# Cross-attention: the place in TensorE's order where the normalised x of the second next tile is turned

## What was changed

PE weighs with the first three chunks right after the scores. Then it waits for the third `p_kept`, turns x of tile n+2, and goes on with chunks 3 to 7, and 8 and 9. The condition of the wait inside `weigh` is rewritten so that chunks 3 to 7 do not wait for the third round.

```diff
         ROUNDS = ((0, 4), (4, 8), (8, KC))
+        BETWEEN = 3
...
-                    else:
+                    if chunks[-1] >= ROUNDS[2][0]:
                         pe.wait_ge(p_kept, 3 * n + 3)
...
+                    weigh(n, u, range(BETWEEN))
                     if before_end(n, 2):
                         pe.wait_ge(p_kept, 3 * n + 3)
                         turn_inner(n + 2, u)
-                    weigh(n, u, range(ROUNDS[2][0]))
+                    weigh(n, u, range(BETWEEN, ROUNDS[2][0]))
                     weigh(n, u, range(ROUNDS[2][0], KC))
```

## The program it belongs to

```python
xn = _layernorm(x, ln_gamma, ln_beta)
q = (xn @ w_q).reshape(B, SQ, NUM_HEADS, DIM_HEAD)
kv = context @ w_kv
k, v = jnp.split(kv, 2, axis=-1)
...
scores = jnp.einsum('bqhd,bkhd->bhqk', q * SCALE, k)
attn = jax.nn.softmax(scores, axis=-1)
out = jnp.einsum('bhqk,bkhd->bqhd', attn, v).reshape(B, SQ, INNER)
out = out @ w_out + b_out
return out * jnp.tanh(gate[0])
```

## The kernel as it stood

| what | value |
|---|---|
| time, median of 3 runs | 2194.39 us |
| the profiled execution's own time | 2189.65 us |
| its span in the profile | 2187.9 us |
| PE busy over the span | 1853.9 us (85%) |
| DVE busy over the span | 1604.1 us (73%) |
| ACT busy over the span | 1071.5 us (49%) |
| from 770 to 1100 us (within the cross-attention): PE, DVE, ACT busy | 316.49, 264.41, 194.73 of 330.00 us |
| granted PE clock from 770 to 1100 us | 1.00 |

### One profiled run, no edit

One profiled execution on the slowest core, in us unless ns is written; L12 is line 12 of the kernel. 1 busy time (PEld: TensorE's weight loads), 2 busy tenths in 40 slices (PEclk: granted clock), 3 DMA queues, 4 the chain that ended last, 5 costly groups with the idle time before them and its releaser, 6 DMA issues. The chain is left out here.

```text
span 2187.9 us, 28819 instructions
## 1 busy us (share of the span) xinstructions
PE 1853.9 (85%) x8960; PEld 1074.6 (49%) x8960; DVE 1604.1 (73%) x4000; ACT 1071.5 (49%) x2744; POOL 625.0 (29%) x952
## 2 busy tenths in 40 slices
PE   6999999999997699999989989798897300699997
PEld 3354444544435366666744434575444100376675
DVE  3877868768743378888754888665888699699995
ACT  2466666667673265556623877342333300245443
POOL 5123232132110012112100450142323003367775
PEclk8899999999999799999989999899999555799999
DMA  8435154055010700000000000003001100000000
GB/s 187 86 58 89 30 85 84 9 98 85 2 59 20 228 2 1 1 1 1 1 1 0 0 0 0 20 0 94 1 18 30 25 0 21 16 15 15 15 16 20
DMA packets 57054, 78.53 MB, mean 36 GB/s; under 512 B 21332, under 2 KB 46283, under 8 KB 53195
## 3 DMA queue, kind: packets, MB, share of 16 engines
q1 hardware_dynamic: 52075, 73.83, 16.1%
q10 hardware_dynamic: 4832, 2.92, 0.5%
HBM read 49.28 MB, written 27.06 MB: 35 GB/s over the span
## 5 line engine op out<-in xcount | busy, mean ns | idle before, releaser
L554 DVE TENSOR_REDUCE nm<-banks 128x1 f32<-128x512 f32 (+3 forms) x608 | 368.8, 656 | 128.4 <-PE banks L750 103.3
L494 ACT ACTIVATE PT<-banks 128x512 f32<-128x512 f32 (+3 forms) x768 | 345.2, 493 | 189.6 <-PE banks L763 176.1
L1757 PE MATMUL banks<-XT,wguT 128*128 128x512 f32 x576 | 253.6, 603 | 8.5 <-ACT room L1749 5.0
L763 PE MATMUL banks<-Qs,XT 99*128 99x512 bf16 (+3 forms) x768 | 249.0, 331 | 10.4 <-ACT PT L494 10.1
L746 PE MATMUL banks<-XT,Qs 96*128 96x512 bf16 (+3 forms) x768 | 235.6, 338 | 20.3 <-DVE nm L554 11.0
L1208 ACT ACTIVATE Pr<-banks,nmx 128x77 f32<-128x77 f32 x512 | 159.0, 329 | 86.4 <-DVE nmx L1080 86.3
L426 POOL TENSOR_SCALAR_AFFINE_SELECT PT<-PT 128x512 f32<-128x512 f32 x128 | 81.3, 635 | 375.3 <-ACT PT L494 375.3
L1757 PEld LDWEIGHTS banks<-XT,wguT 128*128 128x128 f32 x576 | 111.3, 194 | 148.6 <-issue 133.3
L778 PE MATMUL banks<-PT,V 128*32 128x512 f32 (+3 forms) x1536 | 163.7, 498 | 0.0
L2609 PE MATMUL banks<-wguT,h_xqT 128*128 128x352 f32 x512 | 159.7, 465 | 0.1
L763 PEld LDWEIGHTS banks<-Qs,XT 99*128 99x128 bf16 x768 | 73.5, 98 | 172.9 <-ACT PT L494 121.8
(11 more groups left out here) (348 smaller groups left out, 3738.0 us busy)
## 6 DMA issues: line engine op xcount, KB each, us to landing
parts_d<-part SPq DMA_DIRECT2D x96, 128.0 KB, 2.4
Qs<-parts_d SPq DMA_DIRECT2D x96, 128.0 KB, 5.1
XT<-parts_d SPq DMA_DIRECT2D x16, 384.0 KB, 9.5
vw_d<-room SPq DMA_DIRECT2D x32, 154.0 KB
X<-in_x_dram SPq DMA_DIRECT2D x4, 1024.0 KB, 10.9
XT<-parts_d SPq DMA_DIRECT2D x16, 256.0 KB, 6.3
out_dram<-vt_xo SPq DMA_DIRECT2D x32, 128.0 KB, 1.7
D_d<-costs SPq DMA_DIRECT2D x4, 648.0 KB, 8.9
```

The costliest lines, as they stand in the source:

```text
L494: act.activation(PT[:, K % 3, h, 0:n], scores_at(G, k, h)[:, 0:n], ACT.Exp, scale=HD0 ** -0.5).then_inc(exp_done, 1)
L554: dve.tensor_reduce(out, a, AX.X, ALU.max, negate=True).then_inc(s_maxed, 1)
L763: mm = pe.matmul(o[:, 0:q1 - q0], Ks[0:ROWSM, G % NG, h, j * P:(j + 1) * P], Qs[0:ROWSM, G % NG, h, q0:q1], start=True, stop=True)
L1757: mm = pe.matmul(ps[:, m, :], env.wguT[:, c, k, m * P:(m + 1) * P], env.XT[:, c, BLK * b:BLK * b + BLK], start=c == 0, stop=c == CH - 1)
```

## Measured

The edit saved 0.67% of the run time.

The changed kernel takes 2179.76 us (median of 6 runs, 2178.61 to 2185.24), the kernel before in the same comparison 2194.8 us: a ratio of 0.9933, with a 95% interval of 0.9919 to 0.9948. That is 11 to 18 us less. The profiled execution has a span of 2176.9 us.

A forecast was written before the change was run, and what follows sets the result against it. PE was taken to set the pace in cross-attention; removing its wait gives 30 x 0.56 = 16.8 us at most, 11.8 if only shown idle time goes. Taking 16 us: 2194.4 - 16 = 2178.4 us, range 2173 to 2184.

The forecast's parts named there:

- PE sets the pace of the stage: Cross-attention: PE waits once a step, in 30 steps, for DVE's third copy before turning x, 11.8 us in all.
- The gap is larger than the 0.40 us of idle time shown: PE, third scores to turning of x: 0.40 us shown plus 0.16 us hidden, up to 0.56 us a step.
- the 16.8 us which the prediction allowed at most: Whole cross-attention stage: 30 steps x 0.56 us, the most the change could take off.
- The turning of x comes 0.74 us later: PE in each step: three chunks take about 1.30 us, less the gap of 0.56, so turning x comes 0.74 later.
- ACT loses 0.1 to 0.2 us by that: ACT's copy of the turned x: about 0.1 to 0.2 us lost, and with it last exponentials and DVE's last normalisation.
- DVE's 0.61 us of idle time ahead of the first copy of a step: DVE before the next step's first copy: 0.61 us idle, PE arrives 0.56 earlier, so the copy just keeps up.
- The way to the other side: Later turning passes whole through ACT and DVE: a step loses 0.74, gains 0.56; 2199.8 us; chance of slower 0.04.
- 16 us off, 2178.4 us in all: Whole kernel: 16 us taken off 2194.4 us, range 2173 to 2184; faster by over 0.2% given 0.90.

## Looking back

### Why the prediction was right

The main cause of the measured outcome is shown. In 30 steps of the cross-attention PE stood for DVE's copy of the third round of probabilities, because the turning of x writes the bank that this copy reads. The change lets PE weigh with three chunks meanwhile, and a step falls from 10.61 to 9.99 us: 30 x 0.61 = 18.3 us, of which 15 us are seen in the whole (2194.8 to 2179.76 us, a ratio of 0.9933, 0.9919 to 0.9948). With the new order kept and the wait put back ahead of the three chunks, the kernel took 2196.74 us and a step 10.67, beside 2194.43 us for the kernel before in the same comparison; with the old order kept and x turned into another bank, which needs no wait for the copy, it took 2183.77 us and a step 10.22, and what was left of the wait ended with the normalised x. The time follows the wait and not the order.

Point by point, against what the prediction said:

- PE sets the pace of the stage, and its wait for the third copy is lost time. Right: PE was busy for 28.81 of 30 us in the middle of the stage before, and is for 30.00 of 30 now.
- The gap is larger than the 0.40 us of idle time shown, since a matmul begins about 0.16 us before the modelled end of the one ahead of it; so 0.56 us. Right in kind, and 0.05 us a step too small: this is the term that was mis-sized. The turning behind a wait takes 0.27 us to the next matmul, the turning in an unbroken stream 0.21, so that a step gains 0.61 us. In 30 steps that is 1.5 us more than the 16.8 us which the prediction allowed at most.
- The turning of x comes 0.74 us later. Right: it began 1.60 us after the start of the third scores, and begins 2.34 after it now (938.56 to 940.90).
- ACT loses 0.1 to 0.2 us by that. A little less: its copy of the turned x began 2.69 us after the start of the third scores (942.66 to 945.35) and begins 2.76 us after it now, 0.07 us later.
- DVE's 0.61 us of idle time ahead of the first copy of a step take this up, and a small slip ends while PE computes scores. Right in what comes of it, but read from one step: there the 0.61 us are gone now. In six other steps DVE quantises weights for so long that it had no idle time to give; the copy slips by 0.49 us and is done 0.19 us before PE's second turn needs it (946.16 to 946.35). In these steps the slip, and not idle time, takes the later turning up. PE's wait for the copies of the first two rounds is what it was, 1.8 us in 2 waits, both in the last step.
- The way to the other side was that the late turning passes through ACT and DVE to PE's next turns. It is real, and 0.74 us stay short of it: with seven chunks ahead of the turning, 4 x 0.43 = 1.7 us later than in the change, PE waited 24.6 us for DVE's first copies and the kernel took 2204.06 us, a ratio of 1.0054 (1.0034 to 1.0075) to the kernel before.
- 16 us off, 2178.4 us in all; measured were 15.0 us and 2179.76. That the total came out nearer than its term is luck in part. In the two profiled executions the stage, from its first turning to its last, is 15.9 us shorter (756.62 to 1108.03, and 761.32 to 1096.80), and its steps give 18.3. The 2.4 us between lie at its two ends, where PE ran for a while at the lower clock in the one profile and not in the other; the last section has the rows. That this part belongs to the change is not shown. Ahead of the stage, where both kernels run the same instructions, the changed kernel's profile is 4.70 us longer (761.32 to 756.62), and its whole span is only 11.0 us shorter (2187.9 to 2176.9); so the 15.0 us rest on the medians of six runs each, and not on these two profiles.

With one chunk ahead of the turning a step took 10.18 us, and the kernel 2183.97: one chunk of 0.43 us covers most of a gap of 0.56 us, and the wait of 0.13 us that is left still costs its restart, 0.06 us in the turning behind it. Two chunks, and four to six, were not tried.

### What to carry to other kernels

When an engine that sets the pace stands for a buffer in every step, look in its own queue for work that needs nothing of that buffer, and put just enough of it in between: less leaves a wait whose restart is paid in full, more delays whoever needs the result of what was put off. The size of the gap is the distance between the starts of two instructions with the wait and without it, not the idle time that a pipelined engine shows; here 0.40 us were shown and 0.61 gained. A buffer of its own takes such a wait away as well; the Trainium skill's page "Perfetto Trace Analysis" (Optimization Strategy) says that a gap which repeats through a stretch can mean too little SBUF or PSUM, and the trace agrees: 30 gaps of up to 0.4 us for the copy, gone when x was turned into another bank, with a delay of 0.18 us a step left for the normalised x.

### What the runs showed of the hardware

A wait can cost time while the engine shows none. With one chunk ahead of the turning of x, TensorE shows no idle time at the turning, and a step is still 0.19 us longer than with three (10.18 to 9.99). The modelled ends of its matmuls cover what it waits (0.13 us). The rest is in the turning itself, 0.28 us to the next matmul where it is 0.21 in an unbroken stream. The weight load (PEld) of the turning tells the two apart, here in the kernel before, behind its wait, and then in the changed one:

```profile
944.26 0.20 PEld L1245 LDWEIGHTS banks<-ident,xn 128*128 128x128 f32 x2 [0.89 <-DVE PrT L1099]
```

```profile
940.68 0.36 PEld L1246 LDWEIGHTS banks<-ident,xn 128*128 128x128 f32 x2
```

Behind the wait it begins together with the turning (944.26); in the unbroken stream it begins 0.22 us ahead of it (940.68 to 940.90), while the chunk before is still running. With one chunk ahead it begins together with the turning again (941.18).

The granted clock at the two ends of the stage was not the same in the two profiled executions. Ahead of the first turn of probabilities TensorE stood for 3.48 us in the kernel before, and 3.77 in the changed one; then, in windows of the kernel before and of the changed one (busy us of each engine, granted clock, the DMA engines' share and GB/s):

```profile
769.00:773.00 4.00, 3.96 (x16) 2.36 (x17) 1.93 (x3) 1.07 (x7) 0.00 (x0) 1.00 0.00 0
...
1100.00:1105.00 5.00, 4.93 (x24) 4.00 (x23) 1.82 (x7) 0.03 (x1) 1.14 (x3) 1.00 0.00 0
```

```profile
772.90:774.80 1.90, 1.87 (x6) 1.46 (x7) 0.69 (x1) 0.00 (x0) 0.00 (x0) 0.54 0.00 0
774.80:776.60 1.80, 1.80 (x3) 0.57 (x3) 0.00 (x0) 0.00 (x0) 0.00 (x0) 0.54 0.00 0
...
1087.00:1089.50 2.50, 2.43 (x7) 2.08 (x8) 1.76 (x7) 0.00 (x0) 0.82 (x3) 0.52 0.00 0
```

The changed kernel's first turn and first scores ran at 0.54 of full speed, close to the lower of the two levels (1.2 and 2.4 GHz), and so did a part of its last weighting, which follows two waits of 0.88 us. In starts: from the first turn to the second, 3.70 us (772.93 to 776.63) against 2.02 us (769.04 to 771.06), and from the last turning of finished rows but three to the last, 22.70 us (1074.10 to 1096.80) against 21.18 (1086.85 to 1108.03). The stage's opening, up to the first turn, was 0.81 us shorter (761.32 to 772.93 against 756.62 to 769.04). 1.68 + 1.52 - 0.81 = 2.4 us. The Trainium skill's page "TensorE: Matmul & The Clock Gate" (What's actually happening) says that the slow clock is the default and that activity releases it; the trace agrees in that both slow stretches come behind waits, though the kernel before stood for 3.48 and 0.88 us at the same places and kept 1.00. The other kernels differ in this without a rule that the runs would show: with the wait put back, with the other bank and with one chunk, a part of the first step ran at the lower clock and the last weighting did not (4.56 us, as in the kernel before, where the changed one has 5.96); with seven chunks neither did. Each has one profile, so whether the change makes the slow stretches likelier stays open.
